# Graph layer: maxima and exponentials counted map by map, with new step lists on four engines

**Profiler page.** One profiled execution on the slowest core, in us unless ns is written; L12 is line 12 of the kernel. 1 busy time (PEld: TensorE's weight loads), 2 busy tenths in 40 slices (PEclk: granted clock), 3 DMA queues, 4 the chain that ended last, 5 costly groups with the idle time before them and its releaser, 6 DMA issues.

```text
span 360.1 us, 11341 instructions; the slowest of 8 cores (356.9 to 360.1 us)
## 1 busy us (share of the span) xinstructions
PE 328.4 (91%) x4028; PEld 297.3 (83%) x4028; DVE 271.0 (75%) x1312; ACT 253.4 (70%) x941; POOL 142.5 (40%) x211
## 2 busy tenths in 40 slices
PE   7899999999999999999999999998899698978551
PEld 6799999999999999999999998787777577866540
DVE  3657888876678887777667578488898889989773
ACT  2387777777777777777677578567887769769751
POOL 1143555545546555441333343511424412535121
PEclk9999999999999999999999999999999879989865
DMA  7920000040000000600000000000000000100001
GB/s 174 258 83 2 0 3 3 3 118 18 2 1 2 3 2 3 179 2 0 3 3 2 2 3 2 2 2 3 2 3 1 31 2 4 60 3 31 33 29 58
DMA packets 11959, 10.17 MB, mean 28 GB/s; under 512 B 2944, under 2 KB 11904, under 8 KB 11904
## 3 DMA queue, kind: packets, MB, share of 16 engines
q1 hardware_dynamic: 11904, 9.46, 9.2%
HBM read 7.36 MB, written 2.10 MB: 26 GB/s over the span
## 4 chain that ended last, share of the span: by engine, by line
PE 77%; DVE 10%; ACT 8%; DMA 2%; issue 1%; SPq 1%; DVEq 0%; ACTq 0%
PE psum L458 47%; PE psum L490 8%; PE psum L557 7%; PE psum L534 6%; ACT probs_all L1059 5%; PE psum L713 4%; DMA raw_w<-in_attn_w 2%; DVE probs_all L1434 2%; DVE probs_all L1423 2%; PE psum L574 1%; PE psum L744 1%; PE psum L754 1%; DVE probs_t_all L1442 1%; DVE bn L1303 1%; DVE xt_lo L1389 1%
## 5 line engine op out<-in xcount | busy, mean ns | idle before, releaser
L945 ACT ACTIVATE probs_all<-probs_all,neg_max 128x128 f32<-128x128 f32 x192 | 74.1, 390 | 1.7 <-DVE neg_max L1263 1.6
L323 POOL TENSOR_TENSOR probs_all<-probs_all,rcp 128x512 f32<-128x512 f32 x24 | 25.0, 1040 | 91.9 <-DVE rcp L1273 91.9
L1059 ACT ACTIVATE probs_all<-probs_all,neg_max 128x128 f32<-128x128 f32 x128 | 49.6, 389 | 15.7 <-DVE neg_max L1423 15.5
L344 POOL TENSOR_SCALAR x_rows<-y_sum,neg_mean,rstd 128x256 f32<-128x256 f32 x62 | 38.9, 634 | 36.6 <-ACT rstd L971 36.1
L1263 DVE CUSTOM_DVE_ANT_0 probs_all<-psum,attn_mask 128x128 f32<-128x128 f32 x192 | 42.4, 285 | 0.0
L962 ACT ACTIVATE ot_hi<-psum 128x512 fp32r<-128x512 f32 x24 | 14.3, 597 | 33.1 <-PE psum L557 33.1
L945 ACT ACTIVATION_READ_ACCUMULATOR probs_all<-probs_all,neg_max 128x1 f32 x192 | 36.3, 189 | 0.0
L1423 DVE CUSTOM_DVE_ANT_0 probs_all<-psum,graph_mask 128x128 f32<-128x128 f32 x128 | 29.7, 286 | 6.7 <-PE psum L713 6.6
L332 POOL TENSOR_TENSOR x_keep<-x_rows,bias_rows 128x512 f32<-128x512 f32 x24 | 31.2, 1299 | 5.0 <-DMA bias_rows<-in_attn_bo 3.5
L1282 DVE COPY probs_t_all<-psum 128x512 f32<-128x512 f32 x24 | 16.6, 691 | 21.6 <-PE psum L490 21.5
L490 PE MATMUL psum<-ident,probs_all 64*128 64x64 f32 x640 | 28.1, 229 | 3.4 <-DVE probs_all L1434 1.9
(11 more groups left out here) (120 smaller groups left out, 958.5 us busy)
## 6 DMA issues: line engine op xcount, KB each, us to landing
x_rows<-in_x SPq DMA_DIRECT2D x8, 256.0 KB, 5.1
raw_w<-in_attn_w SPq DMA_DIRECT2D x2, 1024.0 KB, 7.9
out<-x_rows SPq DMA_DIRECT2D x8, 256.0 KB, 2.1
raw_w<-in_gcn_w SPq DMA_DIRECT2D x1, 1024.0 KB, 7.3
raw_w<-in_attn_w SPq DMA_DIRECT2D x2, 256.0 KB, 5.2
raw_w<-in_attn_w SPq DMA_DIRECT2D x1, 512.0 KB, 7.9
bias_rows<-in_attn_bo SPq DMA_DIRECT2D x3, 128.0 KB, 3.5
mask_words<-in_adj SPq DMA_DIRECT2D x8, 32.0 KB, 5.3
```

The costliest lines, as they stand in the source:

```text
L323: pool.tensor_tensor(probs[s][:, 0], probs[s][:, 0], rcp[s][:, 0:H].unsqueeze(2).to_broadcast([P, H, N]), ALU.mult).then_inc(probs_ready[0 ...
L344: last = pool.tensor_scalar(x_rows[:, it % NT, s, b], y_sum[s][:, b * D:(b + 1) * D], neg_mean[s][:, b:b + 1], rstd[s][:, b:b + 1], ALU.ad ...
L945: last = act.activation(probs[s][:, b, h, :], probs[s][:, b, h, :], ACT.Exp, scale=-1.0, bias=neg_max[s][:, b * H + h:b * H + h + 1], accu ...
L1059: last = act.activation(job_probs[half][:, b, r], job_probs[half][:, b, r], ACT.Exp, scale=-1.0, bias=neg_max[half][:, b * 4 + r:b * 4 + r ...
```

**Timings so far.**

| | us |
|---|---|
| time, median of 3 runs (361.13 to 362.83) | 361.38 |
| profiled execution, its own time | 361.93 |
| span of its slowest core (8 cores: 356.9 to 360.1) | 360.1 |
| TensorE matmuls busy | 328.4 (91%) |
| VectorE busy | 271.0 (75%) |
| ScalarE busy | 253.4 (70%) |
| GpSimd busy | 142.5 (40%) |
| maxima of the graph layer (L1423), 128 maps | 29.7 busy |
| exponentials of the graph layer (L1059), 128 maps | 49.6 busy |
| gates of the graph layer (L1434), 128 maps | 30.0 busy |

**Computes.**

```python
m = embs @ map_w.T + map_b                      # 8 heads of 32 features
n = sem / norm                                  # sem: m by heads
cos = jnp.einsum('bhsd,bhtd->bhst', n, n)
cos_adj = (cos > THRESHOLD).astype(embs.dtype)
q = (m @ q_w.T + q_b)...; k = (m @ k_w.T + k_b)...
scores = jnp.einsum('bhsd,bhtd->bhst', q, k) / jnp.sqrt(dk)
scores = jnp.where(sm, NEG, scores)
p_attn = jax.nn.softmax(scores, axis=-1) * keep
adj = cos_adj * p_attn
sem_h = (embs @ gcn_map_w.T + gcn_map_b)...     # by heads
Ax = jnp.einsum('hbst,hbtd->hbsd', adj_h, sem_h)
AxW = Ax @ gcn_W.T
denom = adj_h.sum(-1, keepdims=True) + 1.0
out = jax.nn.relu(AxW / denom)
x = _layernorm(x + out)
```

**Modification.**

`job_max` and `job_exp` count one map each instead of a pair. ScalarE waits map by map for the first head of a half (`r == 0`), and for the pair of the other heads; VectorE waits map by map for the last head of a half (`r == 3`), and for the pair of the others. The instructions on data are the same. The step lists of TensorE, ScalarE, VectorE and GpSimd in the graph layer have the same steps in another order.

```diff
             def graph_exps(u, half, r):
 
                 h = 4 * half + r
-                act.wait_ge(job_max, 8 * u + h + 1)
+                done = GB * (8 * u + h)
                 for b in range(GB):
-                    last = act.activation(job_probs[half][:, b, r], job_probs[half][:, b, r], ACT.Exp, scale=-1.0,
-                                          bias=neg_max[half][:, b * 4 + r:b * 4 + r + 1],
-                                          accum_out=row_sum[u % 2][:, b, h:h + 1])
-                last.then_inc(job_exp, 1)
+                    if r == 0:
+                        act.wait_ge(job_max, done + b + 1)
+                    elif b == 0:
+                        act.wait_ge(job_max, done + GB)
+                    act.activation(job_probs[half][:, b, r], job_probs[half][:, b, r], ACT.Exp, scale=-1.0,
+                                   bias=neg_max[half][:, b * 4 + r:b * 4 + r + 1],
+                                   accum_out=row_sum[u % 2][:, b, h:h + 1]).then_inc(job_exp, 1)
...
                 for b in range(GB):
-                    last = dve.tensor_tensor_reduce(job_probs[half][:, b, r], SCORE[:, r, b * N:(b + 1) * N],
-                                                    graph_mask[:, t, s, b], 1.0, FAR, ALU.add, ALU.min,
-                                                    neg_max[half][:, b * 4 + r:b * 4 + r + 1])
-                last.then_inc(job_max, 1)
+                    dve.tensor_tensor_reduce(job_probs[half][:, b, r], SCORE[:, r, b * N:(b + 1) * N],
+                                             graph_mask[:, t, s, b], 1.0, FAR, ALU.add, ALU.min,
+                                             neg_max[half][:, b * 4 + r:b * 4 + r + 1]).then_inc(job_max, 1)
 
             def job_gates(u, half, r):
 
                 h = 4 * half + r
-                dve.wait_ge(job_exp, 8 * u + h + 1)
+                done = GB * (8 * u + h)
                 for b in range(GB):
+                    if r == 3:
+                        dve.wait_ge(job_exp, done + b + 1)
+                    elif b == 0:
+                        dve.wait_ge(job_exp, done + GB)
                     o = (GB + b) * N
...
```

```diff
                 graph_project_q(2)
                 graph_project_k(2)
+                gated_values(0)
+                graph_transpose_x(3)
                 job(1, 1)
-                graph_transpose_x(3)
-                gated_values(0)
+                transpose_out(0)
                 graph_map_value(3, 0)
-                transpose_out(0)
+                transpose_n(2)
                 graph_map_value(3, 1)
-                transpose_n(2)
-                graph_project_q(3)
                 transpose_gates(1, 0)
                 job(2, 0)
+                transpose_gates(1, 1)
+                graph_project_q(3)
                 graph_project_k(3)
-                transpose_gates(1, 1)
+                gated_values(1)
+                job(2, 1)
                 graph_transpose_x(4)
-                gated_values(1)
+                transpose_out(1)
+                transpose_n(3)
                 graph_map_value(4, 0)
-                transpose_out(1)
-                job(2, 1)
+                transpose_gates(2, 0)
+                job(3, 0)
+                transpose_gates(2, 1)
                 graph_map_value(4, 1)
                 graph_project_q(4)
-                transpose_n(3)
                 graph_project_k(4)
-                transpose_gates(2, 0)
-                job(3, 0)
+                job(3, 1)
...
                 graph_exps(1, 0, 0)
+                gates_high(0, 1)
                 graph_exps(1, 0, 1)
                 graph_exps(1, 0, 2)
+                graph_q(2)
+                graph_k(2)
                 graph_exps(1, 0, 3)
-                graph_k(2)
-                graph_q(2)
-                gates_high(0, 1)
+                out_copy(0)
                 graph_xt_hi(3)
+                inverse_norms(2)
                 graph_exps(1, 1, 0)
-                out_copy(0)
-                inverse_norms(2)
...
                 gates_low(6, 0)
-                statistics(ATTN_ITS + 2, 1)
+                output_scale(6)
                 job_maxima(7, 0, 0)
                 job_maxima(7, 0, 1)
-                output_scale(6)
+                gates_low(6, 1)
+                job_gates(7, 0, 0)
                 job_maxima(7, 0, 2)
-                gates_low(6, 1)
                 job_maxima(7, 0, 3)
-                job_gates(7, 0, 0)
                 job_gates(7, 0, 1)
                 job_gates(7, 0, 2)
                 job_gates(7, 0, 3)
+                statistics(ATTN_ITS + 2, 1)
+                output_rows(6)
                 job_maxima(7, 1, 0)
                 job_maxima(7, 1, 1)
                 job_maxima(7, 1, 2)
-                output_rows(6)
                 job_maxima(7, 1, 3)
+                gates_low(7, 0)
                 job_gates(7, 1, 0)
                 job_gates(7, 1, 1)
-                gates_low(7, 0)
```

More of the change, by code:

```diff
@@ L409, in graph_layer @@
                 normalise(LAST, 1)
+                norm_rows(LAST - 1, 1)
                 squares(0)
-                norm_rows(LAST - 1, 1)
                 normalised(0)
+                norm_rows(LAST, 0)
                 squares(1)
@@ L415, in graph_layer @@
                 squares(2)
-                norm_rows(LAST, 0)
                 normalised(2)
+                output_sum(0)
                 squares(3)
-                output_sum(0)
                 normalised(3)
+                norm_rows(LAST, 1)
                 squares(4)
-                norm_rows(LAST, 1)
+                output_sum(1)
                 norm_rows(ATTN_ITS, 0)
-                output_sum(1)
                 normalised(4)
@@ L431, in graph_layer @@
                 output_sum(3)
+                normalised(6)
                 norm_rows(ATTN_ITS + 1, 0)
-                normalised(6)
                 norm_rows(ATTN_ITS + 1, 1)
+                squares(7)
                 output_sum(4)
-                squares(7)
                 normalised(7)
+                norm_rows(ATTN_ITS + 2, 0)
                 output_sum(5)
-                norm_rows(ATTN_ITS + 2, 0)
                 norm_rows(ATTN_ITS + 2, 1)
@@ L783, in graph_layer @@
             def graph_layer():
-                pe.wait_ge(fused_ready, 5)
                 transpose_probs(LAST, 0)
                 graph_transpose_x(0)
+                pe.wait_ge(fused_ready, 5)
                 scores(LAST, 1)
@@ L847, in graph_layer @@
                 job(4, 0)
+                transpose_gates(3, 1)
                 graph_project_q(5)
-                transpose_gates(3, 1)
                 graph_project_k(5)
@@ L854, in graph_layer @@
                 transpose_out(3)
+                transpose_n(5)
                 graph_map_value(6, 0)
-                transpose_n(5)
                 graph_map_value(6, 1)
@@ L870, in graph_layer @@
                 job(6, 0)
+                transpose_gates(5, 1)
                 graph_map_value(7, 1)
-                transpose_gates(5, 1)
                 graph_project_q(7)
@@ L876, in graph_layer @@
                 transpose_out(5)
+                graph_project_k(7)
                 transpose_n(7)
-                graph_project_k(7)
                 transpose_gates(6, 0)
@@ L882, in graph_layer @@
                 gated_values(6)
+                transpose_out(6)
                 job(7, 1)
-                transpose_out(6)
                 transpose_gates(7, 0)
@@ L1085, in graph_layer @@
                 q_out(LAST, 1)
+                v_out(LAST, 1)
                 pt1(LAST, 0)
                 graph_xt_hi(0)
-                v_out(LAST, 1)
+                rstd_of(LAST - 1, 1)
                 ot_hi(LAST, 0)
@@ L1092, in graph_layer @@
                 pt1(LAST, 1)
-                rstd_of(LAST - 1, 1)
                 ot_hi(LAST, 1)
                 inverse_norms(0)
+                graph_k(0)
                 graph_q(0)
-                graph_k(0)
                 graph_n(0)
@@ L1100, in graph_layer @@
                 graph_exps(0, 0, 0)
+                rstd_of(LAST, 0)
                 graph_exps(0, 0, 1)
@@ L1106, in graph_layer @@
                 graph_k(1)
-                rstd_of(LAST, 0)
                 graph_xt_hi(2)
@@ L1110, in graph_layer @@
                 graph_exps(0, 1, 1)
+                graph_n(1)
                 graph_exps(0, 1, 2)
-                graph_n(1)
                 graph_exps(0, 1, 3)
@@ L1115, in graph_layer @@
                 graph_exps(1, 0, 0)
+                gates_high(0, 1)
                 graph_exps(1, 0, 1)
                 graph_exps(1, 0, 2)
+                graph_q(2)
+                graph_k(2)
                 graph_exps(1, 0, 3)
-                graph_k(2)
-                graph_q(2)
-                gates_high(0, 1)
+                out_copy(0)
                 graph_xt_hi(3)
+                inverse_norms(2)
                 graph_exps(1, 1, 0)
-                out_copy(0)
-                inverse_norms(2)
```

(149 more changed lines are left out.)

2 lines of the change are left out of this document (removed).

**Effect.** Faster: a run takes 1.5% less time than it did.

The changed kernel takes 356.23 us (median of 4 runs, against 361.32 us for the kernel before beside it): a ratio of 0.9848, 95% interval 0.9815 to 0.9881, which is 5.5 us (4.3 to 6.7) off 361.4 us. One of the four runs, at 375.19 us, was in a slow state, with two cores of one die at a mean granted clock of 0.89, and the ratio is taken over runs without it. The prediction was 358.4 us, within 354.5 to 363.5 us.

A forecast was written before the change was run, and what follows sets the result against it. The prediction held that no engine bounds the graph layer's end alone, VectorE being nearest at 89% busy. From 361.4 us it took 2 us for the counting and 1 us for the order: 358.4 us, range 354.5 to 363.5 us.

The forecast's parts named there:

- the split: Graph layer: of the 3 us forecast gain, some 2 us from the counting and 1 us from the new order.
- What bounds the layer: Graph layer: no engine holds the end alone; VectorE is nearest, busy 35.47 of 40 us (89%), ScalarE 33.11.
- The counting: Waits between ScalarE and VectorE: earlier first exponentials 2.3 us, last gates at most 1.1 us; some 2 us at the end.
- The order, the step that failed: Graph-layer step lists: 1 us gain, guessed with either sign possible, from VectorE's 4.53 of 40 us idle.
- its strongest way to a loss: TensorE, unit 1's late gates ahead of unit 3's two projections: 3.2 us lost, 364.6 us; slower by over 0.5%: 0.22.

**Why the prediction was right in direction and range, and wrong in the split.**

The main cause of the gain is the new order of the step lists. With the new lists and the old counting in pairs the kernel took 0.9918 of the time before (3.0 us less), with the new counting on the old lists 0.9981 (0.7 us less), and with both 0.9848 (5.5 us less). Which moves in the lists bring it is shown only in part. With two projections of unit 3 put back ahead of unit 1's gates and unit 2's scores on TensorE, in an otherwise unchanged new kernel, it took 1.0029 of the time before: 6.5 us lost, the whole gain and a little more. The new lists need that place, then, but what it gains by itself was not measured. The forecast of 3.0 us less came within its range although its split was wrong: too much for the counting alone and too little for the order made up for each other in part, which is luck.

- **What bounds the layer.** The prediction said that no engine holds the end alone and that VectorE, at 89% busy, has some room. VectorE's part held: its busy time stayed at 271.0 us, so the gain came out of its idle time. But TensorE is about as busy: from 250 to 270 us it was the busier of the two before (18.19 us against 17.67), and its busy time did not stay, at 328.4 us before and 323.7 us after for the same matmuls, with the granted clock from 280 to 290 us at 0.76 before and 1.00 after. The prediction left out this clock. Among cores of like mean granted clock the layer still got shorter by 4.2 us (0.964 and 0.965) and 5.2 us (0.976), so the clock does not account for most of the gain.
- **The counting.** The prediction expected some 2 us from it at the end. The mechanism is in the trace: the first exponential starts about 0.33 us after the half's first maximum instead of 0.54 us. What it is worth depends on the order. On the old lists the counting alone gave 0.7 us (0.0 to 1.3) of the slowest core's time, and 1.6 us of 121.4 us in the layer as the median of the cores. On the new lists it is the step from 0.9918 without it to 0.9848 with it, 2.5 us: 1.7 us for the exponentials and 0.8 us for the gates, the latter within the uncertainty.
- **The order, the step that failed.** The prediction put 1 us on it, as a guess of either sign; measured alone, with the old counting, it was 3.0 us (2.2 to 3.8). The prediction took its size from VectorE's idle time and found no place in the lists for it. Worse, it named a place where the new lists run ahead as its strongest way to a loss: TensorE meets the gates of unit 1 ahead of both projections of unit 3, and if the gates came late, two projections of 1.62 us each would stand behind a wait. There the gates were not late: TensorE starts both halves' transposes without a gap. The prediction priced what stands behind the gates, and not what stands behind the projections. In the kernel before, gates and scores stood behind the projections, and VectorE waited 0.62 us for the transposed gates; the scores for which the projections are made, unit 3's, start only at 279.44 us, some 12 us after the second projection. After, the lead in unit 2 is 3.9 us.
- **VectorE's waits for scores.** On the profiled core they fell from 6.6 to 2.4 us, but not in unit 2: the longest, 2.55 us, stood ahead of the last half's maxima. With the new order in units 4 to 7 alone they fell to 2.2 us as the median of the cores, with it in units 0 to 3 alone they stayed at 5.5 us (5.8 us before).
- **How an engine's list holds another's.** In the run with the two projections put back, the second one waits for a VectorE step that ended at 265.22 us and starts at 265.26, and the transposes behind it start only at 266.95, when it is done. The Trainium skill, on the page "Trainium Architecture — The Big Picture", section "Inside one NeuronCore", states that each engine has its own instruction stream and meets the others only through semaphores; the trace agrees, with that handover of 0.04 us.
- **Where in the layer.** New order for units 0 to 3 alone gave 2.2 us and for units 4 to 7 alone 1.6 us. The one hunk of unit 1 to 3 is thus not all of the order's gain on its own, and of the lead of 3.9 us in unit 2 only 1.4 us is left at the start of unit 5. That the new lists hang on that hunk has its reason on VectorE: its new list reads the map rows after the gates, and the projections write into the banks that those rows must leave first. VectorE stood idle for 2.42 us there with the projections put back.

What stays open: the counting alone (0.7 us) and the order alone (3.0 us) add up to 3.7 of the 5.5 us. In the layer's median they are 1.6 + 2.1 = 3.7 of 4.4 us, so there the order leads by less. That the two help each other fits the rows, as with the new lists and the old counting the gates waited 2.7 us for exponentials and with both 0.4 us, but the rest of 0.7 to 1.8 us is about as large as the uncertainty of the sum. The move of the two projections alone on the old lists was not tried, and neither was one engine's new list alone.

**What to carry to other kernels.**

In a list that an engine works through in order, price a step by who waits behind it: short products that feed a busy engine go ahead of long ones whose result is needed a stage later. When a diff moves long steps behind waiting ones, look at what the long steps were holding up before calling the new wait a risk. When a sum of waits falls, look where in time they fell before tying them to a move: here the waits for scores shrank in the last units, and not at the move that looked like their cause. Finer semaphore counts are worth what the first waiter gains (here 0.21 us in a half), and only where the lists let the next engine use it.

**What the runs showed of the hardware that was not expected.**

The same scores of the last half took 1.17 us at a granted clock of 1.00 on one core and about 2.1 us at 0.50 on another, in one execution of the changed kernel. First the stretch with those scores on core 5, then on core 1, as busy time by engine: the stretch and its length, busy us (instructions) of TensorE's matmuls, its weight loads, VectorE, ScalarE and GpSimd, granted clock, DMA share, GB/s.

```profile
336.20:337.50 1.30, 1.17 (x32) 0.98 (x32) 1.20 (x6) 0.00 (x0) 0.18 (x1) 1.00 0.00 0
```

```profile
333.10:335.30 2.20, 2.16 (x34) 1.94 (x36) 1.50 (x6) 0.00 (x0) 0.19 (x1) 0.50 0.00 0
```

Those are the levels of 2.4 and 1.2 GHz. Both cores had nearly the same gaps on TensorE ahead of it: 1.37, 0.90 and 0.45 us on core 5, which kept the clock, and 1.38 and 0.90 us on core 1. The level in this stretch alone did not decide the time: of the eight cores, cores 0 and 5 had the full clock here, and they were the two slowest (354.1 and 354.2 us). Core 0 had the latest first maximum (237.4 us), and core 5 had been granted 0.83 from 310 to 320 us.

Moved work can cost more than its own time when lists hang on each other: two projections, 2 x 1.69 = 3.4 us, put back in front of gates and scores, cost 4.1 us in the layer's median and 6.5 us in the slowest core's time.
